# A selective-scan layer on eight cores: bank pairs held for fewer steps, sums in two batches, and the diagonal blocks of B moved in groups of 16 time steps

## The chip, the cores and the metric

The kernel runs on all 8 cores of one Trainium2 chip. Each core works on one of the 8 images, alone and with the same program; nothing passes between cores. The metric is the device time in microseconds of the slowest core.

## The reference

An image has 64 x 64 positions, so 4096 time steps, and 96 channels. The first layer widens it to 192 channels, convolves them and scans them in four directions `k`. An attention layer and an fp8 feed-forward layer follow. Only the scan matters here:

```python
x_dbl = einsum('bkdl,kcd->bkcl', xs, x_proj_weight)
dts, Bs, Cs = split(x_dbl, [DT_RANK, DT_RANK + D_STATE], axis=2)
delta = softplus(einsum('bkrl,kdr->bkdl', dts, dt_projs_weight) + dt_projs_bias)
A = -exp(A_logs)                                   # 4 directions, 192 channels, 16 states
def step(hst, inp):
    u_t, d_t, B_t, C_t = inp
    hst = hst * exp(d_t[..., None] * A) + (d_t * u_t)[..., None] * B_t[:, :, None, :]
    return hst, einsum('bkdn,bkn->bkd', hst, C_t)
_, yL = lax.scan(step, h0, (uL, dL, BL, CL))       # 4096 steps
```

So for every direction, channel and state there is a first-order recurrence over 4096 steps, driven by `delta * u * B`, decayed by `exp(delta * A)`, weighed by `C` and summed over the 16 states.

## The kernel before

**Chunks and steps.** The scan stage is 4 directions times 8 chunks of 512 time steps, 32 chunks in all. A chunk has 192 channels x 16 states = 3072 recurrences, worked off in 12 steps (`NSTEP`) of two columns `a` of 128 recurrences each. The step table `STEPS` goes through state group `pr` 0 and 1, and within each through the six channel groups `g` in the order 4, 5, 0, 1, 2, 3 (32 channels each).

**What one step needs.** ScalarE makes the decays (`decays`, L699, two exponentials). TensorE makes the drive (`fill`, 32 products in the source, L965): `du_t` (delta times u, turned so that time lies on the partitions) times `b_diag`, a block-diagonal matrix with B of each time step on its diagonal. The result stands in a pair of PSUM banks. VectorE scans it (L1265, two scans). GpSimd multiplies by C (`weigh`, L282). TensorE sums over the states by a product with `gather` (`sum_states`, L975), into banks 6 and 7 (`Y_BANK`).

**The three bank pairs.** Banks 0 to 5 are three pairs. Each fill takes one, and so do two other items of a chunk: "turn" (`turn_du`, L947: delta times u of the next chunk is transposed there) and "project" (`project`, L928 and L929: the projections of the chunk after next). The table `TAKES` says whose pair an item takes over, and so what it waits for (`pair_free`): fill 7 takes 5's pair and waits for scan 5.

**Order of work.** Each engine runs its own list in order. TensorE's is `PE_PLAN`; "late" is the last batch of sums of the chunk before, "next" are the first fills of the next chunk. `ACT_AT` and `POOL_AT` say at which step ScalarE saves the turned values, begins the softplus, and GpSimd forms delta times u. `AHEAD` puts the exponentials three steps ahead.

**Diagonal blocks of B.** B of a chunk is copied to SBUF (`copy_bc`, L648), turned (`turn_b`, L939, in the upper half of bank 7), saved (`save_bt`, L655) and written by DMA to DRAM with gaps (`store_b`, L396: 32-byte pieces onto a diagonal), in places that were zeroed once. `load_b` (L414) reads whole rows back into `b_diag`, zeros and all. `QD` is the number of time steps, that is of partitions, that one such DMA covers, and a DRAM row holds as many steps as the group has. `b_diag` is used by one state group at a time: `load_b(nx, 0)` waits until fill 5 of the running chunk is done, `load_b(nx, 1)` until fill 11 is.

**SyncE's queue.** All DMAs of the stage are issued by SyncE, in the order of `prepare(nx, then)`: delta of the next chunk to DRAM (L403, L404), `load_b(nx, 0)`, then delta (L433, 4 DMAs for each third) and C (L420, 4 DMAs for each half) broadcast back over the partitions, C and B of the chunk after next to DRAM (L386, L396), `load_b(nx, 1)`, the second half of C. A wait holds all that stands behind it.

Of the kernel before, what the change touches and what calls it, by code (L numbers as in the profile page):

```python
# [7 lines left out]
ALU = mybir.AluOpType  # L8
ACT = mybir.ActivationFunctionType
AX_X = mybir.AxisListType.X  # L10
P = 128
# [12 lines left out]
QD = 32  # L24
# [13 lines left out]
TAKES = {"turn": 0, 3: 1, 4: 2, 5: 3, 6: "turn", "project": 4, 7: 5, 8: 6, 9: 7, 10: 8, 11: "project"}  # L38
# [4 lines left out]
ACT_AT = {"du": 2, "copy": 8, "bt": 9}  # L43
POOL_AT = {"times_u": (9, 10)}

PE_PLAN = ("turn 0", "late 0", "fill 3", "turn 1", "fill 4", "late 1", "fill 5", "fill 6", "project 0", "fill 7", "project 1",
           "fill 8", "sum 0 0", "fill 9", "turn_b", "fill 10", "sum 0 1", "fill 11", "sum 1 0", "next 0", "sum 1 1", "next 1", "next 2")
# [28 lines left out]
def build(nc, io, out):  # L76
    ctx = ExitStack()
    with ctx:
# [127 lines left out]
        y_st = [cv(T) for _ in range(2)]  # L206
        f_dram = [[nc.dram_tensor("b_runs%d%d" % (par, pr), (FLEN,), F32, kind="Internal").ap() for pr in range(NPR)] for par in range(2)]
# [81 lines left out]
        BT_ROWS = slice(DHI, P)  # L289
# [8 lines left out]
        def steps(h, k):  # L298
            return slice((h * NB + k) * TB, (h * NB + k + 1) * TB)
# [5 lines left out]
        COPIES = (4, 2, 2, 2)  # L305
# [9 lines left out]
        class Chunk:  # L315
# [17 lines left out]
            def b_t(self):  # L333
                return bc_raw[self.r0:self.r0 + TB, 0:P // TB * NB * NS].rearrange("p (h k n) -> p h k n", h=2, n=NS)
# [21 lines left out]
        def _(sp):  # L356
# [22 lines left out]
            def image():  # L379

                def store_c(ch):
                    wait_apart(sp, bc_copied, ch.n(1, 1))
                    if not ch.early:
                        for pr in range(NPR):
                            wait_apart(sp, c_loaded[pr], ch.n(16 * NJ, -16 * NJ))
                    sp.dma_start(c_dram[ch.par], bc_raw[ch.d0 + NS:ch.d0 + 2 * NS, :]).then_inc(bc_stored, 16)  # L386

                def store_b(ch, pr):
# [27 lines left out]
                def spread(ch, dst, first_row, loaded):  # L416
                    wait_apart(sp, bc_stored, ch.n(16, 16))
# [17 lines left out]
                def prepare(nx, then):  # L435
                    store_delta(nx)
                    load_b(nx, 0)
# [4 lines left out]
                    if then:  # L442
                        store_c(then)
                        for pr in range(NPR):
                            store_b(then, pr)
                    load_b(nx, 1)
                    load_c(nx, 1)
                def pre(ch, nx):
# [12 lines left out]
                    for pr in range(NPR):  # L461
                        store_b(nx, pr)
# [25 lines left out]
        def _(pool):  # L488
# [10 lines left out]
            def image():  # L499
# [7 lines left out]
                def add_sums(ch):  # L507
# [3 lines left out]
                    pool.wait_ge(y_copied, y_count(COPIES, ch, COPIES[ch.kk] - 1))  # L511
# [66 lines left out]
        def _(act):  # L578
# [52 lines left out]
            def image():  # L631
# [8 lines left out]
                def copy_bc(ch):  # L640
                    act.wait_ge(pre_filled, ch.n(2, 1))
                    if not ch.first:
                        act.wait_ge(bc_stored, ch.n(16, 0))
                        for written in b_written:
                            act.wait_ge(written, ch.n(16 * NQ, 0))
                        act.wait_ge(b_turned, ch.n(1, 0))
                    r = slice(ch.d0, ch.d0 + 2 * NS)
                    act.activation(bc_raw[r, :], bank(2 * ch.made_in)[r, :], ACT.Copy).then_inc(bc_copied, 1)  # L648

                def save_bt(ch):  # L650
                    act.wait_ge(b_turned, ch.n(1, 1))
                    if not ch.first:
                        for written in b_written:
                            act.wait_ge(written, ch.n(16 * NQ, 0))
                    act.activation(ch.b_t(), bank(Y_BANK + 1)[BT_ROWS, 0:2 * NB * NS].rearrange("p (h k n) -> p h k n", h=2, n=NS), ACT.Copy).then_inc(bt_saved, 1)  # L655

# [6 lines left out]
                def pre(ch, nx):  # L663
# [7 lines left out]
                    save_bt(nx)  # L671
                    decays(ch, 2)
                def copy_sums(ch):
# [4 lines left out]
                    act.wait_ge(summed, ch.n(3, 3))  # L678
                    if ch.kk == 2:
                        act.activation(lo, bank(Y_BANK), ACT.Copy).then_inc(y_copied, 1)  # L680
                        act.activation(hi, bank(Y_BANK + 1)[0:DHI, :], ACT.Copy).then_inc(y_copied, 1)
                    else:
# [3 lines left out]
                        act.activation(y_st[1][r, :], bank(Y_BANK + 1)[0:DHI, :], ACT.Copy).then_inc(y_copied, 1)  # L686
# [805 lines left out]
```

## Time and profile before

| | us |
|---|---|
| three runs | 1314.69, 1325.8, 1337.76; median 1325.8 |
| the profiled execution's own time | 1322.21 |
| its span on the slowest core (core 4) | 1320.4 |
| spans of the eight cores | 1298.9 to 1320.4 |
| first start to last start of a scan on core 4 | 123.6 to 1122.4 |

About 2 us lie around the profiled span. Before the scan stage come loads, the input projection and the convolution; after it the normalisation, the attention and the feed-forward layer. Of the span, TensorE is busy 1141.2 us, VectorE 1084.0, GpSimd 992.8 and ScalarE 856.4; SyncE only issues DMAs and is not counted as busy on the page.

### The profile page before, as it was taken

To read this page: it belongs to the slowest core of one execution; us is meant where nothing else is said; L and a number is where in the kernel's file an instruction comes from. 1 tells how busy PE (TensorE), PEld (TensorE's weight loads), DVE (VectorE), ACT (ScalarE), POOL (GpSimd) and SP (SyncE) were. 2 spreads that over 40 slices of the span, in tenths; PEclk is the share of its full clock that TensorE was granted. 3 is DMA by queue.
4 is the path that set the end of the run, shared out by engine and by line. 5 is a ranking of instruction groups with operands and counts; after the bars stand their busy time and mean duration, and the time that the engine had idled before them with its cause. 6 is when DMAs were issued, how large, how long until landed. Compare 5 with 4: busy or idle time off the path is not lost.

```text
span 1320.4 us, 63362 instructions; the slowest of 8 cores (1298.9 to 1320.4 us)
## 1 busy us (share of the span) xinstructions
PE 1141.2 (86%) x27916; PEld 619.7 (47%) x27916; DVE 1084.0 (82%) x1123; ACT 856.4 (65%) x1325; POOL 992.8 (75%) x580
## 2 busy tenths in 40 slices
PE   6926989999989998888999988999998887799676
PEld 3404545555555554545555544555554444122363
DVE  3782988999989998888899999899899899466366
ACT  3464767777776676667776777677766654488134
POOL 2722888999998898888998888888898798135321
PEclk7966999999999999999999999999999899699855
DMA  5004555455555555554555545555555454000001
GB/s 150 1 0 111 128 153 135 130 150 142 136 150 134 133 138 128 130 129 129 130 145 137 149 129 129 129 145 146 139 151 131 119 148 108 0 1 1 0 1 48
DMA packets 142348, 145.04 MB, mean 110 GB/s; under 512 B 67599, under 2 KB 102032, under 8 KB 142076
## 3 DMA queue, kind: packets, MB, share of 16 engines
q1 hardware_dynamic: 142076, 141.00, 42.0%
q8 instruction: 221, 3.62, 1.2%
q14 instruction: 51, 0.42, 0.1%
HBM read 122.57 MB, written 18.35 MB: 107 GB/s over the span
## 4 chain that ended last, share of the span: by engine, by line
PE 55%; DVE 17%; issue 16%; POOL 6%; ACT 3%; SPq 1%; DMA 1%; POOLq 0%; DVEq 0%; ACTq 0%
PE ps L965 24%; DVE arena L1265 13%; PE ps L975 13%; PE ps L928 5%; PE ps L929 4%; PE ps L939 2%; POOL arena L282 2%; POOL arena L540 1%; ACT arena L699 1%; PE ps L1139 1%; DVE arena L268 1%; POOL arena L574 1%; DVE u_hi L1249 1%; PE ps L888 1%; PE ps L947 1%
## 5 line engine op out<-in xcount | busy, mean ns | idle before, releaser
L1265 DVE TENSOR_TENSOR_SCAN arena<-arena,ps 128x512 f32<-128x512 f32 x768 | 909.9, 1252 | 114.4 <-PE ps L965 111.1
L282 POOL TENSOR_TENSOR arena<-arena 128x1024 f32<-128x1024 f32 x384 | 759.4, 1992 | 106.5 <-DVE arena L1265 104.4
L965 PE MATMUL ps<-arena 64*32 64x128 f32 x24576 | 486.3, 282 | 97.6 <-issue 61.7
L699 ACT ACTIVATE arena<-arena,expA 128x512 f32<-128x512 f32 x768 | 485.1, 713 | 106.7 <-PE ps L975 100.8
L965 PEld LDWEIGHTS ps<-arena 64*32 64x32 f32 x24576 | 369.8, 106 | 342.9 <-issue 338.3
L975 PE MATMUL ps<-arena,gather 128*32 128x512 f32 x1536 | 270.8, 619 | 9.4 <-POOL arena L282 7.4
L662 ACT ACTIVATE arena<-ps 128x256 f32<-128x256 f32 x64 | 31.3, 491 | 123.4 <-PE ps L947 123.2
L928 PE MATMUL ps<-u_lo,xw_lo 128*128 128x512 f32 x128 | 75.0, 669 | 25.5 <-DVEq L150 25.4
L975 PEld LDWEIGHTS ps<-arena,gather 128*32 128x32 f32 x1536 | 45.9, 109 | 95.8 <-issue 81.9
L506 POOL TENSOR_TENSOR arena<-arena,u_hi 128x512 f32<-128x512 f32 x32 | 41.0, 1280 | 40.5 <-ACT arena L638 40.5
L929 PE MATMUL ps<-u_hi,xw_hi 128*128 128x512 f32 x128 | 67.6, 610 | 0.0
L574 POOL TENSOR_TENSOR arena<-arena 128x512 f32<-128x512 f32 x16 | 32.5, 2059 | 26.9 <-ACT arena L605 26.9
L545 POOL TENSOR_TENSOR arena<-arena,power 128x4 f32<-128x4 f32 x8 | 8.1, 1011 | 50.8 <-DVE arena L1314 50.8
L638 ACT ACTIVATE arena<-ps,dtb 128x512 f32<-128x512 f32 x64 | 42.0, 686 | 5.7 <-PE ps L929 5.3
L550 POOL TENSOR_TENSOR arena<-arena,power 128x4 f32<-128x4 f32 (+1 forms) x12 | 16.6, 1382 | 37.4 <-DVE arena L1353 37.3
L638 ACT ACT_TABLE_LOAD x32 | 41.1, 1283 | 1.3 <-DMA delta_rows<-arena 0.7
L699 ACT ACT_TABLE_LOAD x32 | 41.1, 1283 | 0.6
L506 POOL TENSOR_TENSOR arena<-arena,u_lo 128x512 f32<-128x512 f32 x32 | 41.3, 1289 | 0.0
L929 PEld LDWEIGHTS ps<-u_hi,xw_hi 128*128 128x128 f32 x128 | 25.4, 198 | 32.7 <-issue 32.7
L655 ACT ACTIVATE arena<-ps 64x128 f32<-64x128 f32 x32 | 8.8, 274 | 48.2 <-PE ps L939 48.1
L928 PEld LDWEIGHTS ps<-u_lo,xw_lo 128*128 128x128 f32 x128 | 20.0, 194 | 41.6 <-issue 41.6
L904 PE MATMUL ps<-arena 96*128 96x512 f32 x90 | 38.8, 592 | 0.0
(157 smaller groups left out, 950.0 us busy)
## 6 DMA issues: line engine op xcount, KB each, us to landing
arena<-delta_rows SPq DMA_DIRECT2D x384, 128.0 KB, 3.2
arena<-b_runs SPq DMA_DIRECT2D x256, 128.0 KB
arena<-c_rows SPq DMA_DIRECT2D x256, 128.0 KB, 3.2
delta_rows<-arena SPq DMA_DIRECT2D x32, 256.0 KB, 3.0
delta_rows<-arena SPq DMA_DIRECT2D x32, 128.0 KB, 3.8
b_runs<-arena SPq DMA_DIRECT2D x256, 4.0 KB, 2.0
b_runs<-arena SPq DMA_DIRECT2D x4, 512.0 KB, 5.6
arena<-in_x SPq DMA_DIRECT2D x4, 384.0 KB, 7.0
```

The lines of the kernel that those rows point to most:

```text
L282: return eng.tensor_tensor(ch.weighed(s)[:, :, flip], ch.span(s)[:, :, flip], c_row[:, :, flip], ALU.mult)
L506: pool.tensor_tensor(by_block(du[v]), in_time(t_l[v]), in_time(u_lo[:, ch.dir, cols] if v else u_hi[:, cols]), ALU.mult).then_inc(du_done, 1)
L574: pool.tensor_tensor(acc_lo[:, c, :], acc_lo[:, c, :], product[:, m % NSLOT, :], ALU.add).then_inc(added, 1)
L638: act.activation(t_l[v], bank(2 * ch.made_in + v), ACT.Softplus, bias=dtb[:, 1 - v, ch.k:ch.k + 1]).then_inc(delta_done, 1)
L662: act.activation(du_t[ch.par][:, :, d], bank(2 * ch.turned_in + v)[:, 0:NB * w].rearrange("p (k d) -> p k d", d=w), ACT.Copy).then_inc(dut ...
L699: act.activation(ch.span(s, a), delta_rep[:, g, :], ACT.Exp, scale=expA[:, ch.k, i:i + 1]).then_inc(decay_ready, 1)
L904: mm = pe.matmul(bank(c).rearrange("p (r w) -> p r w", w=W), wconv[:, t, :], xT_img[:, c * ROWS + dy:c * ROWS + dy + ROWS, dx:dx + W], sta ...
L928: pe.matmul(bank(2 * ch.made_in + v), xw_lo[:, ch.k, out], u_lo[:, ch.dir, cols], start=True, stop=False)
L929: pe.matmul(bank(2 * ch.made_in + v), xw_hi[:, ch.k, out], u_hi[:, cols], start=False, stop=True).then_inc(pre_filled, 1)
L965: mm = pe.matmul(to, du_t[ch.par][rows, k, g * CW:(g + 1) * CW], spots[rows, j, :, :], start=True, stop=True)
L975: mm = pe.matmul(bank(bk)[row:row + CW, :], gather[:, :], ch.weighed(s, a), start=(s == first_step(g) and a == 0), stop=(s == last_step(la ...
L1265: dve.tensor_tensor_scan(ch.span(s, a)[:, flip], ch.span(s, a)[:, flip], driven[:, :, a][:, flip], before, ALU.mult, ALU.add).then_inc(sca ...
```

## The change

- `TAKES`: "turn" gives its pair to fill 5 in place of 6; "project" takes it from step 3 in place of 4 and gives it to fill 9 in place of 11. `PE_PLAN`, `ACT_AT` and `POOL_AT` are set to that.
- The sums go in two batches of six steps in place of three of four. The sums of the last two channel groups are cut into two halves of 256 time steps that stand on different partitions of bank 7, so that four strips of bank 7 are used; the copies and additions behind them are cut in the same way.
- B is turned by four transposes at the start of "turn", in the unused columns of the bank of the turned `du`, for the next chunk, and saved to a buffer of its own (`b_cols`, two of them). Before, it was turned for the chunk after next by eight products. `copy_bc` now writes its rows in blocks, so that C goes to DRAM in two DMAs.
- `QD` is 16 in place of 32. The rows in DRAM are half as long, and `store_b` and `load_b` each issue 8 DMAs for a state group in place of 4. `store_b` now stands at the beginning of `prepare`, right behind `store_delta`.

```diff
-QD = 32
+QD = 16
 NQ = P // QD
-TAKES = {"turn": 0, 3: 1, 4: 2, 5: 3, 6: "turn", "project": 4, 7: 5, 8: 6, 9: 7, 10: 8, 11: "project"}
+TAKES = {"turn": 0, 3: 1, 4: 2, 5: "turn", "project": 3, 6: 4, 7: 5, 8: 6, 9: "project", 10: 7, 11: 8}
-ACT_AT = {"du": 2, "copy": 8, "bt": 9}
-POOL_AT = {"times_u": (9, 10)}
+ACT_AT = {"du": 1, "copy": 6}
+POOL_AT = {"times_u": (8, 9)}
...
+        def b_turn(ch):
+            return bank(Y_BANK + 1 if ch.first else 2 * ch.turned_in)[:, NB * DHI:NB * DHI + NB * NS]
+        Y_HI = [(slice(h * DHI, (h + 1) * DHI), slice(h * T // 2, (h + 1) * T // 2)) for h in range(2)]
...
-                    sp.dma_start(c_dram[ch.par], bc_raw[ch.d0 + NS:ch.d0 + 2 * NS, :]).then_inc(bc_stored, 16)
+                    for h in range(HALVES):
+                        sp.dma_start(c_dram[ch.par][:, h * NB * TB:(h + 1) * NB * TB].rearrange("n (k t) -> n k t", t=TB),
+                                     by_block(bc_raw[ch.d0 + NS:ch.d0 + 2 * NS, :])[:, h, :, :]).then_inc(bc_stored, 16)
...
                     for q in range(NQ):
-                        h, r0 = q * QD // TB, q * QD % TB
                         spots = bass.AP(to.tensor, to.offset + q * QD * TROW, [[TROW + RUN, QD], [QRUN, NB], [1, RUN]])
-                        sp.dma_start(spots, ch.b_t()[r0:r0 + QD, h, :, pr * RUN:(pr + 1) * RUN]).then_inc(b_written[pr], 16)
+                        sp.dma_start(spots, b_cols[ch.par][q * QD:(q + 1) * QD, :, pr * RUN:(pr + 1) * RUN]).then_inc(b_written[pr], 16)
...
                 def prepare(nx, then):
                     store_delta(nx)
+                    for pr in range(NPR):
+                        store_b(nx, pr)
                     load_b(nx, 0)
...
                     if then:
                         store_c(then)
-                        for pr in range(NPR):
-                            store_b(then, pr)
                     load_b(nx, 1)
...
                 def decays(ch, s):
                     if not ch.first:
-                        act.wait_ge(summed, ch.n(3, s // 4 - 2))
+                        act.wait_ge(summed, ch.n(NPR, pr + 1 - NPR))
...
                 def turn_b(ch):
-                    for h in range(2):
-                        for k in range(NB):
-                            at = (h * NB + k) * NS
-                            mm = pe.matmul(bank(Y_BANK + 1)[BT_ROWS, at:at + NS], bc_raw[r, steps(h, k)], ident[r, r], start=True, stop=True)
+                    for k in range(NB):
+                        mm = pe.transpose(b_turn(ch)[:, k * NS:(k + 1) * NS], bc_raw[r, k * P:(k + 1) * P], ident[r, r])
...
-                    for s in range(4 * batch, 4 * batch + 4):
+                    for s in range(NG * batch, NG * batch + NG):
                         g = STEPS[s][1]
+                        if g < NG - 2:
+                            mm = gather_rows(bank(Y_BANK)[CW * g:CW * (g + 1), :], ch.weighed(s, a), s, g)
+                        else:
+                            for rows, cols in Y_HI:
+                                row = rows.start + CW * (g - (NG - 2))
+                                mm = gather_rows(bank(Y_BANK + 1)[row:row + CW, cols], ch.weighed(s, a)[:, cols], s, g)
```

SyncE's queue, one full chunk. Before (`b_runs` are the diagonal blocks in DRAM; x is how many stand in a row):

```order
L403 DMA delta_rows<-arena 128x512
L404 DMA delta_rows<-arena 64x512
L414 DMA arena<-b_runs 32x4x256 x4
L433 DMA arena<-delta_rows 32x2x512 x4
L420 DMA arena<-c_rows 32x1024 x4
L433 DMA arena<-delta_rows 32x2x512 x8
L386 DMA c_rows<-arena 16x512
L396 DMA b_runs<-arena 32x4x8 x8
L414 DMA arena<-b_runs 32x4x256 x4
L420 DMA arena<-c_rows 32x1024 x4
```

SyncE's queue, the same chunk after:

```order
L403 DMA delta_rows<-arena 128x512
L404 DMA delta_rows<-arena 64x512
L396 DMA b_runs<-arena 16x4x8 x16
L414 DMA arena<-b_runs 16x4x128 x8
L433 DMA arena<-delta_rows 32x2x512 x4
L420 DMA arena<-c_rows 32x1024 x4
L433 DMA arena<-delta_rows 32x2x512 x8
L386 DMA c_rows<-arena 16x4x64 x2
L414 DMA arena<-b_runs 16x4x128 x8
L420 DMA arena<-c_rows 32x1024 x4
```

The writes of the blocks moved from the end of the chunk to its beginning, and a chunk has 56 DMAs in place of 39.

TensorE, from "turn" to fill 8. Before (L965 are fills, 32 products each; L975 sums; L947 turns; L928 and L929 projections):

```order
L947 MATMUL ps<-ident,arena 128x64 x4
L975 MATMUL ps<-arena,gather 32x512 x4
L965 MATMUL ps<-arena 32x128 x32
L947 MATMUL ps<-ident,arena 128x128 x4
L965 MATMUL ps<-arena 32x128 x32
L975 MATMUL ps<-arena,gather 32x512 x4
L965 MATMUL ps<-arena 32x128 x64
L928 MATMUL ps<-u_lo,xw_lo 128x512
L929 MATMUL ps<-u_hi,xw_hi 128x512
L965 MATMUL ps<-arena 32x128 x32
L928 MATMUL ps<-u_lo,xw_lo 128x512
L929 MATMUL ps<-u_hi,xw_hi 128x512
```

TensorE after, from fill 3 (the first row) to fills 7, 8 and 9 (the last); L934 and L942, the turns of B and of `du`, now stand together ahead of it:

```order
L960 MATMUL ps<-arena 32x128 x32
L968 MATMUL ps<-arena,gather 32x256 x4
L968 MATMUL ps<-arena,gather 32x512 x4
L960 MATMUL ps<-arena 32x128 x64
L968 MATMUL ps<-arena,gather 32x256 x4
L968 MATMUL ps<-arena,gather 32x512 x4
L927 MATMUL ps<-u_lo,xw_lo 128x512
L928 MATMUL ps<-u_hi,xw_hi 128x512
L960 MATMUL ps<-arena 32x128 x32
L927 MATMUL ps<-u_lo,xw_lo 128x512
L928 MATMUL ps<-u_hi,xw_hi 128x512
L960 MATMUL ps<-arena 32x128 x96
```

The first half of the projections moved one fill forward, ahead of fill 6, and both halves of the last batch of sums now stand behind fills 3 and 5.

## Rows read from the trace of the kernel before

**Rows 1.** Groups by line: busy us, mean ns | idle before, releasers.

```profile
L1265 DVE TENSOR_TENSOR_SCAN arena<-arena,ps 128x512 f32<-128x512 f32 x768 | 909.9, 1252 | 114.4 <-PE ps L965 111.1 <-ACT arena L699 2.1
L282 POOL TENSOR_TENSOR arena<-arena 128x1024 f32<-128x1024 f32 x384 | 759.4, 1992 | 106.5 <-DVE arena L1265 104.4
L965 PE MATMUL ps<-arena 64*32 64x128 f32 x24576 | 486.3, 282 | 97.6 <-issue 61.7 <-DVE arena L1265 24.1 <-DMA arena<-b_runs 9.8
L975 PE MATMUL ps<-arena,gather 128*32 128x512 f32 x1536 | 270.8, 619 | 9.4 <-POOL arena L282 7.4 <-issue 2.0
```

**Rows 2.** Line L1265: count, ns min/median/max, first and last start us.

```profile
L1265 DVE TENSOR_TENSOR_SCAN arena<-arena,ps x768: 1192/1255/1283, 123.6 to 1122.4; 128x512 f32<-128x512 f32 x192
```

**Rows 3.** Waits, all engines: us in total, times, longest.

```profile
DVE arena L1265 <- PE ps L965: 111.1, 124, 24.2
PE ps L965 <- issue: 61.7, 70, 2.2
```

**Rows 4.** Timeline of VectorE: start us, us, what.

```profile
657.44 23.57 DVE L1265 TENSOR_TENSOR_SCAN arena<-arena,ps 128x512 f32<-128x512 f32 x20 [0.55 <-PE ps L965]
```

**Rows 5.** Timeline of TensorE: one projection, fills and batches of sums.

```profile
675.38 1.13 PE L928 MATMUL ps<-u_lo,xw_lo 128*128 128x512 f32 x2
...
677.29 1.20 PE L965 MATMUL ps<-arena 64*32 64x128 f32 x64
678.42 1.91 PE L975 MATMUL ps<-arena,gather 128*32 128x512 f32 x8
680.26 1.20 PE L965 MATMUL ps<-arena 64*32 64x128 f32 x64
...
686.50 1.06 PE L975 MATMUL ps<-arena,gather 128*32 128x512 f32 x8
687.50 1.19 PE L965 MATMUL ps<-arena 64*32 64x128 f32 x64
```

**Rows 6.** Timeline of SyncE's queue, one chunk.

```profile
633.48 1.84 SPq L420 DMA_DIRECT2D arena<-c_rows  x4
635.65 0.34 SPq L403 DMA_DIRECT2D delta_rows<-arena  x1
636.04 1.21 SPq L404 DMA_DIRECT2D delta_rows<-arena  x1
641.13 2.48 SPq L414 DMA_DIRECT2D arena<-b_runs  x4
643.79 1.86 SPq L433 DMA_DIRECT2D arena<-delta_rows  x4
645.83 2.29 SPq L420 DMA_DIRECT2D arena<-c_rows  x4
648.29 5.13 SPq L433 DMA_DIRECT2D arena<-delta_rows  x8
653.69 0.31 SPq L386 DMA_DIRECT2D c_rows<-arena  x1
654.18 5.75 SPq L396 DMA_DIRECT2D b_runs<-arena  x8
660.12 3.51 SPq L414 DMA_DIRECT2D arena<-b_runs  x4
```

**Rows 7.** Single issues of SyncE by line: ns min/median/max.

```profile
L396 SPq DMA_DIRECT2D b_runs<-arena x256: 302/432/2697, 111.1 to 1062.5; - x128
...
L414 SPq DMA_DIRECT2D arena<-b_runs x256: 544/599/2106, 115.4 to 1093.2; - x128
...
L433 SPq DMA_DIRECT2D arena<-delta_rows x384: 302/427/2798, 113.0 to 1087.9; - x192
```

**Rows 8.** Waits of SyncE's queue: us in total, times, longest.

```profile
SPq L147 <- PE ps L965: 142.5, 31, 8.8
...
SPq L147 <- ACT arena L699: 18.6, 15, 2.7
SPq L147 <- POOL arena L282: 12.5, 14, 2.4
```

More of the change, by code:

```diff
@@ L42 @@
 SAVE_AT, ADD_AT = 5, 5
-ACT_AT = {"du": 2, "copy": 8, "bt": 9}
-POOL_AT = {"times_u": (9, 10)}
-PE_PLAN = ("turn 0", "late 0", "fill 3", "turn 1", "fill 4", "late 1", "fill 5", "fill 6", "project 0", "fill 7", "project 1",
-           "fill 8", "sum 0 0", "fill 9", "turn_b", "fill 10", "sum 0 1", "fill 11", "sum 1 0", "next 0", "sum 1 1", "next 1", "next 2")
+ACT_AT = {"du": 1, "copy": 6}
+POOL_AT = {"times_u": (8, 9)}
+PE_PLAN = ("turn 0", "turn 1", "fill 3", "late 0", "fill 4", "fill 5", "late 1", "project 0", "fill 6", "project 1", "fill 7",
+           "fill 8", "fill 9", "sum 0 0", "fill 10", "sum 0 1", "fill 11", "next 0", "next 1", "next 2")
 NPOOL, NWDVE = len(POOL_WEIGHS), len(DVE_WEIGHS)
@@ L206, in build @@
         y_st = [cv(T) for _ in range(2)]
+        b_cols = [cv(NB * NS).rearrange("p (k n) -> p k n", n=NS) for _ in range(2)]
         f_dram = [[nc.dram_tensor("b_runs%d%d" % (par, pr), (FLEN,), F32, kind="Internal").ap() for pr in range(NPR)] for par in range(2)]
@@ L685, in copy_sums @@
                         act.activation(y_st[0], bank(Y_BANK), ACT.Copy).then_inc(y_copied, 1)
-                        act.activation(y_st[1][r, :], bank(Y_BANK + 1)[0:DHI, :], ACT.Copy).then_inc(y_copied, 1)
+                        for rows, cols in Y_HI:
+                            act.activation(y_st[1][r, cols], bank(Y_BANK + 1)[rows, cols], ACT.Copy).then_inc(y_copied, 1)
                 def begin_softplus(ch):
@@ L702, in body @@
                     for s in range(NSTEP):
-                        for v in range(2):
-                            if nx and s == ACT_AT["du"]:
+                        if nx and s == ACT_AT["du"]:
+                            save_bt(nx)
+                            for v in range(2):
                                 save_du(nx, v)
@@ L709, in body @@
                             begin_softplus(then)
-                        if then and s == ACT_AT["bt"]:
-                            save_bt(then)
                         if s + AHEAD < NSTEP:
@@ L970, in sum_states, with gather_rows @@
                         pe.wait_ge(y_copied, y_count(COPIES, previous(ch), COPIES[previous(ch).kk]))
[L971 to L972 removed]
+                    wait_weighed(lambda eng, *w: eng.wait_ge(*w), pe, ch, NG * batch + NG - 1)
+                    def gather_rows(out, moving, s, g):
+                        return pe.matmul(out, gather[:, :], moving, start=(s == first_step(g) and a == 0), stop=(s == last_step(lambda p, q: q == g) and a == 1))
+                    for s in range(NG * batch, NG * batch + NG):
                         g = STEPS[s][1]
[L974 to L976 removed]
+                        if g < NG - 2:
+                            mm = gather_rows(bank(Y_BANK)[CW * g:CW * (g + 1), :], ch.weighed(s, a), s, g)
+                        else:
+                            for rows, cols in Y_HI:
+                                row = rows.start + CW * (g - (NG - 2))
+                                mm = gather_rows(bank(Y_BANK + 1)[row:row + CW, cols], ch.weighed(s, a)[:, cols], s, g)
                     if a == 1:
@@ L1000, in body @@
                         elif what == "late" and not ch.first:
-                            sum_states(before, 2, *at)
+                            sum_states(before, NPR - 1, *at)
                         elif what == "turn" and nx:
@@ L1009, in body @@
                             project(then, *at)
-                        elif what == "turn_b" and then:
-                            turn_b(then)
                         elif what == "next" and nx:
```

48 lines of the change are left out of this document (18 added, 30 removed).

## The prediction

> **What bounds the kernel now.** Read the groups by line first [rows 1], then where the scans lie in time [rows 2]. The scans run from 123.6 to 1122.4 us, three quarters of the span, and the change touches nothing of weight outside of them. From the first to the last of 768 scans there are 767 starts, so a chunk of 24 takes 998.8 / 767 x 24 = 31.25 us. Undisturbed, 20 scans take 23.57 us [rows 4], 1.18 each, 28.3 us for a chunk. The other 2.9 us are VectorE's waits. Nearly all of them end with a fill of TensorE: 111.1 us, of which 24.2 are the one wait at the very start [rows 3], so 86.9 / 32 = 2.7 us a chunk. GpSimd's 384 weighings of 1.99 us [rows 1] are 23.9 us a chunk and follow the scans. So the kernel is bound by VectorE, with TensorE close behind.
>
> TensorE's timeline [rows 5] shows why fills are late in the second half of a chunk: from projection to projection, fill and sums it runs without a pause. A start-to-start distance is what an item costs there. A fill costs 678.42 - 677.29 = 1.13 us, half a projection 677.29 - 675.38 = 1.91, a batch of sums on four strips 687.50 - 686.50 = 1.00, and the first batch, on only two strips, 680.26 - 678.42 = 1.84. A fill that may start when a scan ends has 2 x 1.18 = 2.36 us until it is wanted, so fill and first batch (2.97) don't fit. In addition TensorE stood still for 61.7 us with nothing to wait for that the profile shows [rows 3], 1.9 us a chunk.
>
> Then read the queue that no busy share tells of, SyncE's. The chunk shown [rows 6] has 39 issues, and their rows sum to 24.72 us. The queue's waits for work, on TensorE 142.5, ScalarE 18.6 and GpSimd 12.5 us [rows 8], are 173.6 us over 31 bodies that prepare a next chunk: **5.6 us of slack a chunk**. 24.7 and 5.6, with the small waiting instructions between, make up the 31 us. SyncE is no bound today, but it is the fourth engine within a fifth of the chunk.
>
> **What the change takes off TensorE.** With two batches of six steps each half-batch uses four strips for 512 columns and four for 256: by the rows of two against four strips, an extra 512 columns on a strip cost 0.84, so 256 cost 0.42, and a half-batch 1.42. Four of them are 5.7 us against 2 x 1.84 + 4 x 1.00 = 7.7: 2.0 us less a chunk. Turning B in four transposes is less work than in eight products, but I take nothing for it. The new order puts one stretch in the way: fill 3, sums, fills 4 and 5, sums, projection, fill 6, projection, fill 7. That is 5 x 1.13 + 2 x 1.42 + 2 x 1.91 = 12.3 us between the end of scan 1 and the start of scan 7, which lie 5 x 2.36 = 11.8 us apart. It leaves 0.5 us, and with the handovers at both ends 0.7 us of stall. Standing still for nothing (1.9 a chunk) strikes this stretch with 12.3 / 28.3 of its time, 0.8 us. So by TensorE alone a chunk would stall 1.5 us where it now stalls 2.7, a gain of 1.2 x 31 = 37 us. From step 8 on there is slack: the first sums stand behind fill 9.
>
> The copy of the sums in three pieces, the turned B saved ahead of `du` (fill 5 waits for it) and the softplus two steps earlier move ScalarE's work, whose exponentials run some steps ahead. I cost them at nothing; without that cover they would show as waits of VectorE on L698.
>
> **What the change puts on SyncE.** A chunk gets 8 more writes of the blocks (16 for 8), 8 more loads of half the size (16 for 8), and one more write of C: 17 issues. No wait is added, but everything behind an issue waits for it. The trace of before has no DMA of 16 rows and 4 runs, so I bound the price of one.
>
> Quiet rows: L433 takes 1.86 / 4 = 0.465 us an issue, L414 2.48 / 4 = 0.62, L420 1.84 / 4 = 0.46 [rows 6], L396 0.43 by its median [rows 7], with the gap behind it 0.475. The writes of 32-byte pieces cost as much as L433's loads of 128 KB, so the price goes neither by bytes nor by pieces. I take 0.475 for the 8 added writes (3.8) and L433's 0.465 for all 16 loads, because halving L414 leaves it the number of runs that L433 has: 7.4 less today's 8 x 0.62 = 5.0, so 2.5. With 0.36 for the write of C that is 6.6 us.
>
> These are quiet prices. At quiet prices the chunk shown would be 8 x 0.475 + 8 x 0.62 + 12 x 0.465 + 8 x 0.46 + 0.34 + 0.48 + 0.31 = 19.2 us, and it took 24.72, a factor 1.29: some issues take over 1 us (maxima of 2.1 to 2.8 [rows 7]). New issues will meet the same, so 6.6 x 1.29 = **8.5 us a chunk**, against 5.6 of slack. Once SyncE is late it never waits, and its own work sets the period: 2.9 us longer, 34.1 for a chunk. The place where it shows is fill 0 of the next chunk ("next 0"), which needs `b_loaded[0]`: VectorE waits once per chunk, ahead of step 0. TensorE's gain is then idle time.
>
> The sum: 31 x 2.9 = 90 us. The first chunk's drive waits for 4 writes and 4 loads more and one write of C, 9 quiet issues less the cheaper loads, about 3.5 us. From the profiled execution's 1322.2 us: 1322.2 + 90 + 3.5 = **1416 us**. The median of the runs is 3.6 us higher than the profiled execution, well within their scatter.
>
> The lower bound of SyncE's price is the quiet one: 6.6 - 5.6 = 1.0 us a chunk, 1357 us. The upper one takes the new loads at what L414 took in this chunk, (2.48 + 3.51) / 8 = 0.75, and the writes at 5.75 / 8 = 0.72: 5.8 + 6.0 + 0.4 = 12.2, 6.6 over the slack, 1530 us. I stay nearer the middle, since the halved load resembles L433.
>
> **Rivals.**
>
> 1. *Faster: an issue of half the rows is cheap.* SyncE then still waits for fill 5 and TensorE's gain counts. For it: the shortest issue of L396 and L433 is 302 ns [rows 7], and L414, the dearest, is the one with the most bytes in many runs. Against it: the medians of 427 and 432 at sizes 32 times apart. It decides at this point: the 32 issues of blocks cost now 5.75 + 5.99 = 11.7 in the chunk shown and may cost 11.7 + 5.6 - 0.4 = 16.9, which is 0.53 us each with all disturbances. Below that, 1322 + 3 - 37 = 1288 us.
> The Trainium skill, page "DMA: Bandwidth & Descriptors", section "Anatomy of one DMA — SWDGE (gpsimd) path", has about 50 ns for a sequencer's dispatch and calls the generation of descriptors small. Its path is GpSimd's, and by it 17 issues would cost 0.9 us and this rival would hold; the trace of SyncE's queue, with 430 to 620 ns an issue, speaks against it.
>
> 2. *No difference.* The price falls between: SyncE is late by a few tenths of a microsecond a chunk, or not at all, and TensorE's new stretch stalls as long as the old one did, because its slack of each fill is under the 1 to 2 us for which TensorE stands still (the longest is 2.2 [rows 3]). 1322 +- 20 us.
>
> 3. *Much slower.* The new loads keep L414's price or dearer: 1490 to 1530 us, as above.
>
> **Chances.** The forecast, 1350 to 1490 us, has 0.62; rival 3 has 0.05; rival 2 has 0.14; rival 1 has 0.19. The runs of before lie 0.9% to either side of their median, so a few per cent can be told from no change and 2% is about the limit. Faster by over 2% is 0.19, within 0.14, slower 0.67. The range of 1290 to 1490 us leaves out rival 3 and about half of rival 1.
>
> **What the profile after would show.** SyncE's waits for TensorE, 142.5 us before, fall to nearly nothing, and its timeline shows issue after issue. The 16 writes of a chunk take about 8 x 2 x 0.6 = 10 us. VectorE's idle time stands ahead of step 0, once a chunk, behind a fill that waited for a DMA of `b_runs`, and the period is about 34 us. The idle time ahead of steps 8 to 11 is gone, and some 0.7 us stand ahead of step 7. A batch of sums takes 1.4 to 1.5 us. DMA bytes fall by 16 to 17 MB (64 loads of 256 KB less), and nothing comes of it, as no wait of before is for bandwidth. I am wrong if SyncE still waits several microseconds a chunk for fill 5, if an issue of 16 rows takes about 0.3 us, or if VectorE waits for exponentials.

## The result, and the profile after

The changed kernel takes 1501.34 us (median of four runs, 1493.1 to 1510.09) against 1327.67 for the kernel before (four runs). The ratio is 1.133, with an interval of 1.128 to 1.139: 13% slower. Ratios here are taken between undisturbed executions, since the program at times runs some per cent longer with a lower granted clock on the four cores of one die (once 1358.61 us for the kernel before). The forecast was 1416 us with a range up to 1490, so the direction came and the size was almost twice as large. The profiled execution took 1502.42 us, 180.2 more than the one of before.

The page of the kernel after: busy time, the chain that ended last by engine and by line, and the groups that answer to [rows 1].

```profile
PE 1118.4 (75%) x28044; PEld 675.8 (45%) x28044; DVE 1087.1 (72%) x1124; ACT 855.1 (57%) x1356; POOL 992.2 (66%) x580
...
SPq 59%; issue 13%; PE 9%; POOL 7%; DVE 5%; DMA 3%; ACT 3%; POOLq 0%; DVEq 0%; ACTq 0%
SPq L414 21%; SPq L396 17%; SPq L433 10%; SPq L420 7%; POOL arena L283 3%; DVE arena L1263 2%; PE ps L960 2%; DMA arena<-delta_rows 1%; SPq L386 1%; POOL arena L538 1%; PE ps L968 1%; PE ps L1137 1%; SPq L404 1%; DVE arena L269 1%; POOL arena L572 1%
...
L1263 DVE TENSOR_TENSOR_SCAN arena<-arena,ps 128x512 f32<-128x512 f32 x768 | 912.0, 1253 | 284.0 <-ACT arena L698 175.8
...
L698 ACT ACTIVATE arena<-arena,expA 128x512 f32<-128x512 f32 x768 | 491.3, 713 | 467.6 <-DMA arena<-delta_rows 401.4
L960 PE MATMUL ps<-arena 64*32 64x128 f32 x24576 | 521.7, 313 | 267.2 <-DMA arena<-b_runs 151.2
...
L968 PE MATMUL ps<-arena,gather 128*32 128x256 f32 (+1 forms) x2048 | 216.7, 541 | 6.9 <-POOL arena L283 4.8
```

No engine has more work: the scans take 912.0 us (909.9 before, [rows 1]) and the sums fell from 270.8 to 216.7. But 59% of the chain is SyncE issuing DMAs, and the blocks of B alone are 38 points of that (21 the loads, 17 the writes). VectorE's idle time ahead of the scans rose from 114.4 to 284.0 us.

Where the scans lie, and who waits for whom (us in total, times, longest), answering to [rows 2, 3]:

```profile
L1263 DVE TENSOR_TENSOR_SCAN arena<-arena,ps x768: 1194/1256/1283, 125.0 to 1293.8; 128x512 f32<-128x512 f32 x192
```

```profile
ACT arena L698 <- DMA arena<-delta_rows: 401.4, 64, 14.9
...
DVE arena L1263 <- ACT arena L698: 175.8, 64, 8.0
PE ps L960 <- DMA arena<-b_runs: 151.2, 33, 12.6
DVE arena L1263 <- PE ps L960: 106.7, 79, 25.9
```

The scans now stretch over 1168.8 us in place of 998.8, and 1168.8 / 767 x 24 = 36.6 us is a chunk, 31.25 before. 170.0 of the 179.9 us by which the span grew lie here. The longest waits of SyncE's queue in the whole kernel, answering to [rows 8]:

```profile
SPq L147 <- POOLq L150: 118.5, 1, 118.5
SPq L147 <- DVEq L150: 87.9, 2, 78.5
SPq L473 <- DVE arena L1406: 70.7, 4, 48.0
SPq L147 <- ACT arena L644: 4.5, 1, 4.5
```

The first and the third lie behind the scans, and of the second 78.5 us lie ahead of them and 9.4 behind; all below the last are shorter still. The waits for fills (142.5), exponentials (18.6) and weighings (12.5) are gone. SyncE issues without a pause, as its timeline of one chunk shows; it answers to [rows 6]:

```profile
618.18 0.34 SPq L403 DMA_DIRECT2D delta_rows<-arena  x1
618.57 0.48 SPq L404 DMA_DIRECT2D delta_rows<-arena  x1
619.24 10.77 SPq L396 DMA_DIRECT2D b_runs<-arena  x16
630.19 5.38 SPq L414 DMA_DIRECT2D arena<-b_runs  x8
635.75 1.85 SPq L433 DMA_DIRECT2D arena<-delta_rows  x4
637.78 1.73 SPq L420 DMA_DIRECT2D arena<-c_rows  x4
639.70 4.79 SPq L433 DMA_DIRECT2D arena<-delta_rows  x8
644.75 0.77 SPq L386 DMA_DIRECT2D c_rows<-arena  x2
645.70 5.66 SPq L414 DMA_DIRECT2D arena<-b_runs  x8
651.54 3.34 SPq L420 DMA_DIRECT2D arena<-c_rows  x4
655.53 0.34 SPq L403 DMA_DIRECT2D delta_rows<-arena  x1
```

From L403 to the next L403 are 37.35 us, against a period of 36.6 on average. A block write costs 10.77 / 16 = 0.67 us here, a block load (5.38 + 5.66) / 16 = 0.69. The single issues, answering to [rows 7]:

```profile
L396 SPq DMA_DIRECT2D b_runs<-arena x512: 302/427/2326, 109.7 to 1253.0; - x171
```

```profile
L414 SPq DMA_DIRECT2D arena<-b_runs x512: 543/594/2197, 115.8 to 1274.1; - x171
```

**The halved load costs 594 ns at the median, the full one cost 599.** Half the rows, each half as long: a quarter of the bytes (32 KB in place of 128), the same price. The blocks' bytes as a whole are halved, as there are twice as many loads.

VectorE's timeline over the same chunk, answering to [rows 4]:

```profile
640.96 4.79 DVE L1263 TENSOR_TENSOR_SCAN arena<-arena,ps 128x512 f32<-128x512 f32 x4 [5.38 <-PE ps L960]
647.38 9.48 DVE L1263 TENSOR_TENSOR_SCAN arena<-arena,ps 128x512 f32<-128x512 f32 x8 [1.62 <-ACT arena L698]
657.36 2.45 DVE L1263 TENSOR_TENSOR_SCAN arena<-arena,ps 128x512 f32<-128x512 f32 x2 [0.50 <-PE ps L960]
660.40 11.83 DVE L1263 TENSOR_TENSOR_SCAN arena<-arena,ps 128x512 f32<-128x512 f32 x10 [0.59 <-PE ps L960]
677.12 4.79 DVE L1263 TENSOR_TENSOR_SCAN arena<-arena,ps 128x512 f32<-128x512 f32 x4 [4.89 <-ACT arena L698]
```

A chunk begins with a pause of about 5 us: here it is ended once by a fill, which had waited for `b_runs`, and once by exponentials, which had waited for delta. Over the 31 chunks behind the first, exponentials end it 26 times (136.2 us) and a fill 5 times (28.0 us). Both had waited for the same queue. Later pauses are 0.5 to 0.6 us ahead of steps 6 and 7, and one of 1.6 at step 2.

TensorE from fill 3 to fill 7 of this chunk, answering to [rows 5], and its granted clock (third from the end; before it the busy times of the engines) over the beginning and the rest of that stretch:

```profile
645.90 1.96 PE L960 MATMUL ps<-arena 64*32 64x128 f32 x64
647.79 2.79 PE L968 MATMUL ps<-arena,gather 128*32 128x256 f32 x16
650.51 2.31 PE L960 MATMUL ps<-arena 64*32 64x128 f32 x128
652.75 1.50 PE L968 MATMUL ps<-arena,gather 128*32 128x256 f32 x16
654.18 1.12 PE L927 MATMUL ps<-u_lo,xw_lo 128*128 128x512 f32 x2
```

```profile
644.00:650.50 6.50, 6.40 (x90) 3.38 (x89) 4.88 (x5) 3.95 (x9) 3.98 (x3) 0.50 0.38 95
650.50:660.20 9.70, 9.70 (x292) 5.70 (x296) 8.81 (x8) 7.74 (x15) 8.51 (x5) 0.99 0.40 110
```

By start-to-start distances fill 3 takes 1.89 us and the first sums 2.72 at a granted clock of 0.50 (1.2 GHz); the second batch takes 1.43 at 0.99 (2.4 GHz). The low stretch begins just behind a pause of 1.85 us in which TensorE waited for a scan.

### The profile page after: what moved, and what is told of

Its sections match the earlier page's. It is cut to its first block, busy times and chain, and to the rows that moved or that the text cites. A ratio compares the mean times of both kernels' runs of the same rounds, so it can differ in the third digit from the quotient of the medians.

```text
span 1500.3 us, 64193 instructions; the slowest of 8 cores (1464.5 to 1500.3 us)
## 1 busy us (share of the span) xinstructions
PE 1118.4 (75%) x28044; PEld 675.8 (45%) x28044; DVE 1087.1 (72%) x1124; ACT 855.1 (57%) x1356; POOL 992.2 (66%) x580
## 2 busy tenths in 40 slices
DMA packets 154642, 127.31 MB, mean 85 GB/s; under 512 B 80399, under 2 KB 114832, under 8 KB 154364
## 4 chain that ended last, share of the span: by engine, by line
SPq 59%; issue 13%; PE 9%; POOL 7%; DVE 5%; DMA 3%; ACT 3%; POOLq 0%; DVEq 0%; ACTq 0%
SPq L414 21%; SPq L396 17%; SPq L433 10%; SPq L420 7%; POOL arena L283 3%; DVE arena L1263 2%; PE ps L960 2%; DMA arena<-delta_rows 1%; SPq L386 1%; POOL arena L538 1%; PE ps L968 1%; PE ps L1137 1%; SPq L404 1%; DVE arena L269 1%; POOL arena L572 1%
## 5 line engine op out<-in xcount | busy, mean ns | idle before, releaser
L1263 DVE TENSOR_TENSOR_SCAN arena<-arena,ps 128x512 f32<-128x512 f32 x768 | 912.0, 1253 | 284.0 <-ACT arena L698 175.8
L698 ACT ACTIVATE arena<-arena,expA 128x512 f32<-128x512 f32 x768 | 491.3, 713 | 467.6 <-DMA arena<-delta_rows 401.4
L960 PE MATMUL ps<-arena 64*32 64x128 f32 x24576 | 521.7, 313 | 267.2 <-DMA arena<-b_runs 151.2
L960 PEld LDWEIGHTS ps<-arena 64*32 64x32 f32 x24576 | 431.6, 118 | 446.0 <-issue 442.7
L968 PE MATMUL ps<-arena,gather 128*32 128x256 f32 (+1 forms) x2048 | 216.7, 541 | 6.9 <-POOL arena L283 4.8
L968 PEld LDWEIGHTS ps<-arena,gather 128*32 128x32 f32 x2048 | 58.3, 118 | 70.9 <-issue 42.5
L928 PE MATMUL ps<-u_hi,xw_hi 128*128 128x512 f32 x128 | 66.3, 600 | 0.0
L942 PE MATMUL ps<-ident,arena 64*128 64x64 f32 (+1 forms) x256 | 41.3, 301 | 1.0 <-issue 1.0
L548 POOL TENSOR_TENSOR arena<-arena,power 128x4 f32<-128x4 f32 (+1 forms) x12 | 16.6, 1383 | 37.4 <-DVE arena L1352 37.2
L1060 PE MATMUL ps<-arena,u_lo 128*64 128x512 f32 (+3 forms) x64 | 36.9, 687 | 5.0 <-POOL arena L538 5.0
L928 PEld LDWEIGHTS ps<-u_hi,xw_hi 128*128 128x128 f32 x128 | 24.8, 194 | 31.7 <-issue 31.7
```

The lines of the kernel that those rows point to most:

```text
L698: act.activation(ch.span(s, a), delta_rep[:, g, :], ACT.Exp, scale=expA[:, ch.k, i:i + 1]).then_inc(decay_ready, 1)
L928: pe.matmul(bank(2 * ch.made_in + v), xw_hi[:, ch.k, out], u_hi[:, cols], start=False, stop=True).then_inc(pre_filled, 1)
L960: mm = pe.matmul(to, du_t[ch.par][rows, k, g * CW:(g + 1) * CW], spots[rows, j, :, :], start=True, stop=True)
L968: return pe.matmul(out, gather[:, :], moving, start=(s == first_step(g) and a == 0), stop=(s == last_step(lambda p, q: q == g) and a == 1))
L1263: dve.tensor_tensor_scan(ch.span(s, a)[:, flip], ch.span(s, a)[:, flip], driven[:, :, a][:, flip], before, ALU.mult, ALU.add).then_inc(sca ...
```

## The experiments

The theory (A) going in: SyncE's queue is the bound, by the number of its issues and by the price of the block loads, which doesn't fall with their size. The rival (B): the new order on TensorE and ScalarE is to blame. Ratios are to the kernel before, run on the same chip.

**1. The change with groups of 32 time steps.** 40 issues a chunk, all else as changed.

```diff
-QD = 16
+QD = 32
```

> The changed kernel with groups of 32 time steps again (QD = 32), all else of the change kept; SyncE has 40 issues a chunk in place of 56. Theory A (SyncE's issues set the period): SyncE needs about 36.3 - 8 x 0.61 - 6.0 = 25.4 us a chunk, waits again, and the time falls to what TensorE and VectorE allow, 1285 to 1320 us, with the waits of L698 for delta_rows and of the fills for b_runs gone. Theory B (the new order of pairs, sums and exponentials is what costs): the time stays near 1500 us.

Measured: 1344.84 us, ratio 1.018 (1.010 to 1.026), above the 1285 to 1320 of theory A. SyncE's waits are back:

```profile
SPq L147 <- ACT arena L698: 138.4, 65, 5.7
...
SPq L147 <- PE ps L960: 17.9, 15, 3.1
```

So the groups of 16 are worth about 157 of the 174 us, and the rest of the change loses about 18 (24 by the ratio, 13 to 34 by its interval) rather than winning 37. VectorE's pauses lie ahead of steps 4, 6 and 7, 0.6 to 1.0 us each. Over the scans the granted clock is 0.94 (0.98 before), and around one fill 3 (the second row below) it reads 0.50 again. In the 10.9 us ahead of it TensorE stood still for 2.8:

```profile
505.90:516.80 10.90, 8.06 (x340) 5.30 (x336) 10.49 (x10) 6.86 (x11) 10.90 (x7) 1.00 0.51 151
516.90:523.60 6.70, 6.70 (x95) 3.71 (x95) 5.49 (x5) 3.54 (x7) 4.67 (x4) 0.50 0.56 146
```

**2. The kernel before with groups of 16.** The reverse test: the old order, with 16 loads and 16 writes.

```diff
-QD = 32
+QD = 16
```

> The kernel before with groups of 16 time steps alone (QD = 16): 55 issues a chunk in place of 39. Theory A: SyncE needs 25.4 + 8 x 0.61 + 6.0 = 36.3 us a chunk, so 1322 + 31 x (36.3 - 31.25) = 1480 us, 1460 to 1510. Theory B: 1326 us, or a little less because fewer bytes move.

Measured: 1471.7 us, ratio 1.114 (1.106 to 1.122). The groups of 16 cost 144 us under the old order (150 by the ratio) and 157 under the new one. No wait of SyncE for a fill, an exponential or a weighing of the scan stage is left, and the load has the same price:

```profile
L414 SPq DMA_DIRECT2D arena<-b_runs x512: 543/594/2043, 116.5 to 1241.0; - x171
```

Under the old order delta stands ahead of the writes, and the lateness shows elsewhere: VectorE's pauses lie ahead of steps 6 and 7 (3.5 and 1.8 us a chunk), mostly behind fills that waited for the second load of blocks.

```profile
PE ps L965 <- DMA arena<-b_runs: 151.6, 33, 13.3
```

Theory A holds in both directions; B has the 18 to 24 us that are left.

**3. One DMA for each broadcast in place of four.** C and delta in one DMA a piece, 42 issues a chunk; the source pattern gets an outermost dimension of 4 that picks the rows of states.

```diff
-for j in range(NJ):
-    sp.dma_start(dst[j * CW:(j + 1) * CW, :], rows[j:j + 1, :].to_broadcast([CW, 2 * T])).then_inc(loaded, 16)
+src = bass.AP(rows.tensor, rows.offset, [[2 * T, NJ], [0, CW], [1, 2 * T]])
+sp.dma_start(dst, src).then_inc(loaded, 16)
```

> The changed kernel (groups of 16), but C and delta are broadcast over the partitions by one DMA each where there were four; delta goes to DRAM in 3 DMAs in place of 2, with two rows of a pair side by side. Same bytes, 42 issues a chunk in place of 56. Theory A with a price per issue: SyncE needs 36.3 - 14 x 0.53 = 28.9 us or a bit more, since the larger issues may cost 0.5 to 0.6 each; the time falls to 1300 to 1340 us. If an issue's price goes by its bytes or rows instead, SyncE needs what it needed and the time stays at 1470 to 1500 us. Theory B: 1500 us.

The writes of delta were changed too: three DMAs, whose DRAM side has an outermost dimension of 2.

Measured: 1803.25 us, ratio 1.366 (1.356 to 1.376), far from what was expected. The row of the scan stage shows a DMA share of 0.25, where the changed kernel has 0.42 over its scans, for the same bytes:

```profile
128.00:1610.00 1482.00, 967.07 (x27250) 605.34 (x27250) 928.35 (x788) 706.18 (x1133) 892.26 (x493) 0.79 0.25 81
```

The Trainium skill, page "DMA: Bandwidth & Descriptors", section "Why a DMA increments its semaphore by 16 and not by 1", says that a DMA uses the largest number of engines up to 16 that divides the slowest dimension of both patterns; for the broadcasts here that is 4. The trace agrees: by its DMA records exactly 4 packets are in flight for 40% of this stretch and 16 or more for under 1%, where the changed kernel has 16 or more for 20% of its own. The broadcasts are late, and issues behind them get long, as the two writes of C show:

```profile
728.08 6.01 SPq L386 DMA_DIRECT2D c_rows<-arena  x2
```

```profile
ACT arena L700 <- DMA arena<-delta_rows: 619.0, 96, 18.4
```

The two writes of C took 0.77 us in the kernel after and 6.01 here. This run says nothing on the number of issues, since it changed another thing at the same time; experiment 5 asks again.

**4. The block load as one run on both sides.** The number of DMAs, bytes and waits stay. Each partition is filled with one run of the length of the row, so the blocks stand in the wrong places.

```diff
-sp.dma_start(b_diag[pr][rows, :, at:at + QRUN], runs.rearrange("p (k w) -> p k w", w=QRUN)).then_inc(b_loaded[pr], 16)
+sp.dma_start(b_both[rows, pr * NB * PITCH:pr * NB * PITCH + TROW], runs).then_inc(b_loaded[pr], 16)
```

> The changed kernel, but load_b writes its rows in one contiguous run per partition, without placing the four blocks (so the drives, and the output, are of wrong values; the same bytes move, in the same number of DMAs, and all waits stand). It measures why an issue of L414 takes 0.59 us and the others 0.43. If it is because the two sides differ in shape (contiguous rows against four runs): L414 falls to 0.43, SyncE saves 16 x 0.165 = 2.6 us a chunk, and the time falls by 80 us to about 1420. If it is something of reading DRAM or of this size, the time stays at 1500 us. Theory B: 1500 us in either case.

Measured: 1414.54 us, ratio 1.070 (1.062 to 1.077), 87 us less than the change.

```profile
L414 SPq DMA_DIRECT2D arena<-b_runs x512: 311/420/2100, 116.8 to 1180.5; - x171
```

The median fell from 594 to 420 ns: 0.174 x 512 = 89 us. With a gap of some 0.045 it is the 0.465 us that the prediction had put on the load, and the time is near the 1416 that came of it. What makes L414 dear is neither rows nor bytes but that each DRAM row, one run, is spread over four runs of a partition. Four runs alone don't do it: a block write (L396, 16x4x8) has as many pieces on either side, and costs 427 ns.

**5. Fewer issues, same bytes.** The first two thirds of delta come in 4 DMAs of 256 KB in place of 8 of 128; 52 issues a chunk.

```diff
-pair = delta_dram[ch.par][2 * CW * i:2 * CW * (i + 1), :].rearrange("(g c) t -> c g t", c=CW)
+g0, g1 = (0, 4) if i == 1 else (4, 6)
+groups = delta_dram[ch.par][CW * g0:CW * g1, :].rearrange("(g c) t -> c g t", c=CW)
```

> The changed kernel (groups of 16), but the first two thirds of delta are loaded together, by 4 DMAs of 256 KB in place of 8 of 128 KB; the same bytes, spread over the DMA engines as before, 52 issues a chunk in place of 56. Theory A: an issue has a price of its own, so 4 x 0.52 = 2.1 us a chunk go and the time falls by 31 x 2.1 = 65 us to about 1436 us. If the price of an issue goes by its bytes: 1500 us. And if fewer, larger transfers were what made the run with one DMA per broadcast slow (1803 us), this one is slower than 1501 too; if that was its spreading over 4 engines only, it is not.

Measured: 1442.03 us, ratio 1.093 (1.087 to 1.098): 59 us less for 128 issues fewer, 0.46 us each; 1436 was expected.

```profile
L436 SPq DMA_DIRECT2D arena<-delta_rows x256: 308/432/1715, 114.9 to 1199.4; - x128
```

Half of these 256 issues carry 256 KB and half 128; apart, their medians are 428 and 432 ns. In the changed kernel an issue of 128 KB costs 427 and one of the 2 KB of a block write 427. The time of an issue goes by the DMA and its shape, not by its bytes.

**6 to 9. The 18 us that are left with groups of 32.** All four start from experiment 1. Experiments 6 and 9 move the second half of the projections behind fill 7 and the second sums ahead of fill 5; 6 also moves the first sums ahead of fill 3. Experiment 7 does fill 2 twice, meant to keep TensorE from standing still ahead of fill 3; 8 has the order of 6 and the second fill.

```diff
 e1: "fill 3", "late 0", "fill 4", "fill 5", "late 1", "project 0", "fill 6", "project 1", "fill 7"
 e6: "late 0", "fill 3", "fill 4", "late 1", "fill 5", "project 0", "fill 6", "fill 7", "project 1"
 e9: "fill 3", "late 0", "fill 4", "late 1", "fill 5", "project 0", "fill 6", "fill 7", "project 1"
```

> The changed kernel with groups of 32 and another order on TensorE: late 0 ahead of fill 3, late 1 ahead of fill 5, and the second half of the projections behind fill 7 in place of ahead of it. Theory C1 (groups of 32 left the stretch fill 3 to fill 7 as the bound, with 1.0 us of idle time ahead of step 6 and 0.65 ahead of step 7): that stretch loses 1.9 us, the waits ahead of steps 6 and 7 go, and the time falls from 1345 by up to 31 x 1.2 = 37 us to about 1308 us. Theory C2 (TensorE's granted clock, 0.94 in the scan stage against 0.98 to 0.99 before, is what costs): the order alone changes less, 1330 to 1345 us, and the clock stays low just after the turns.

> The changed kernel with groups of 32, and TensorE works fill 2 of the next chunk off twice (the same products into the same pair, so the values are the same), where it would else stand still ahead of the turns. Theory C2 (the pause there lowers the granted clock for the next 3.4 us or more, which makes fills and sums of steps 3 to 4 late): the clock in the stage rises from 0.94 to 0.97 or more, the idle time ahead of step 4 falls, and the time falls by 10 to 20 us to about 1330 us. Theory C1: 1345 us or a few more.

> Both of the two edits: the other order and fill 2 of the next chunk worked off twice, groups of 32. If both causes are real and add up: about 1295 us, faster than the kernel before by over 2%. If only the order matters, as with the order alone; if only the clock matters, as with the double fill alone.

> The changed kernel with groups of 32 and a third order on TensorE: fill 3, late 0, fill 4, late 1, fill 5, project 0, fill 6, fill 7, project 1. The order tried before it took away the idle time ahead of steps 6 and 7, but left 1.1 us a chunk ahead of step 3, since fill 3 stood behind late 0. If that wait is a matter of order alone: it goes, 31 x 1.0 = 30 us less, of which the stretch to fill 6 gives back 10: 1300 us. If late 0 is late in itself (it waits for GpSimd's last weighing, and the granted clock is low there): the wait moves from step 3 to step 4, and the time is 1315 to 1325 us.

| | us | ratio |
|---|---|---|
| 6, new order | 1322.31 | 1.000 (0.997 to 1.004) |
| 7, fill 2 twice | 1383.14 | 1.050 (1.044 to 1.055) |
| 8, both | 1375.95 | 1.042 (1.036 to 1.047) |
| 9, other new order | 1321.4 | 1.006 (1.001 to 1.011) |

The time of 6 lies between its two cases, 9 is within its second one, and 7 and 8 are far slower than any of theirs. Both orders win back about what experiment 1 lost, and no more. VectorE's pauses ahead of steps 6 and 7, 0.96 and 0.57 us a chunk in experiment 1, are 0.24 and 0.02 in 6, which has 1.48 ahead of step 3 instead, and 0.54 and 0 in 9. So the place where fill 7 is late was seen rightly. The second fill 2 failed. It put 1.1 us of work on TensorE ahead of fill 3 and hardly lifted the clock: granted were 0.95 from 150 to 1150 us, and 0.94 in experiment 1. But it didn't take the pause away either: in the 8 us ahead of the turns TensorE stood still for 2.0 us at the median in experiment 1 and for 3.1 in 7. So whether work in that pause would raise the clock was not tested. That the low clock around fill 3 costs something is plain from the durations; what would raise it stays open.

**10. Groups of 64.** 32 issues a chunk, twice the block bytes of experiment 1.

```diff
-QD = 16
+QD = 64
```

> The changed kernel with groups of 64 time steps: 2 writes and 2 loads a state group, 32 issues a chunk, and twice the bytes of B of the groups of 32 (1 MB a state group). Theory A (issues, and not bytes, bound the groups of 16): SyncE has slack as with groups of 32, and the time is TensorE's, 1335 to 1355 us as with groups of 32. If bytes matter as well: the DMA share rises from 0.52 to 0.65, transfers land later, and the time rises above 1360 us.

Measured: 1461.7 us, ratio 1.107 (1.101 to 1.113), 117 us slower than experiment 1, so outside theory A and in the case that bytes matter as well, although SyncE has less to do and waits more (207.6 us for exponentials, 148.4 for fills). TensorE is late, and it waits for nothing that the profile shows:

```profile
DVE arena L1263 <- PE ps L960: 237.7, 171, 24.8
PE ps L960 <- issue: 186.1, 125, 5.8
```

In experiment 1 that second row reads

```profile
PE ps L960 <- issue: 89.2, 81, 2.7
```

and the block loads don't appear among TensorE's waits but for the 11.3 us at the very start. The DMA share of the stretch from 125 to 1100 us is 0.63 against 0.52. That transfers land later, as that case had it, is no wait of TensorE here.

**11 and 12. The merged delta loads where SyncE has slack:** the edit of experiment 5 on experiment 9 and on the kernel before.

> As the third order with groups of 32, and the first two thirds of delta loaded together (4 issues a chunk less). Theory A: SyncE waits several us a chunk with groups of 32, so 4 issues less are worth nothing, and the time is that of the third order alone, within 0.5%. If SyncE's lateness still matters there: 10 to 20 us less.

> The kernel before, with the first two thirds of delta loaded together: 35 issues a chunk in place of 39, the same edit that took 59 us off the changed kernel. Theory A: SyncE has 5.6 us of slack a chunk here, so the edit is worth nothing: 1318 to 1332 us. If an issue costs wherever it stands: 1322 - 60 = 1265 us.

Measured: 11 is 1364.62 us, ratio 1.035 (1.030 to 1.040), 43 slower than 9. 12 is 1340.8 us, ratio 1.016 (1.011 to 1.021). For both no loss was expected. TensorE's standing still, in 11 and then in 12:

```profile
PE ps L963 <- issue: 138.0, 82, 4.7
```

```profile
PE ps L968 <- issue: 86.4, 102, 2.7
```

The standing still rose from 92.4 to 138.0 us (9 to 11), from 61.7 to 86.4 (before to 12) and from 89.2 to 186.1 (1 to 10): 46, 25 and 97 us, where the times rose by 43, 21 and 117. In each of the three the transfers were made larger, and in 10 the bytes of the blocks were doubled as well. But the total alone doesn't set the time, and it doesn't need larger transfers to rise: experiment 6 has 109.3 us of it and is level with the kernel before, which has 61.7; from 1 to 7 it rose to 123.9 and the time by 38 with the same DMAs; from 6 to 8 it stayed at 109 and the time rose by 54. In 11 the exponentials wait 120.7 us for delta as well, but VectorE waits for exponentials for only 6.7.

## Why the prediction was wrong in size and right in kind

**SyncE as the bound: right.** Its waits fell to nothing, the chunk's period is its own work, and 1, 2, 4 and 5 each change that work and move the time with it.

**The step that failed** is "I take 0.475 for the 8 added writes (3.8) and L433's 0.465 for all 16 loads, because halving L414 leaves it the number of runs that L433 has". The load kept its 594 ns. With 0.62 for each of the 16, the loads add 5.0 quiet us where I had 2.5. The missing 2.5, times 1.29, are 3.2 us a chunk, 99 us in all, more than the whole miss. The disturbance and the slack weren't exact either, and erred the other way: with the right price the prediction's own sum gives (3.8 + 5.0 + 0.36) x 1.29 - 5.6 = 6.2 us a chunk over today's 31.25, so 37.4 and a time of about 1518 us, where 36.4 to 36.6 and 1502.4 were measured. (In the chunk shown after, the rows sum to 35.1 us. The quiet prices give 16 x 0.475 + 16 x 0.62 + 12 x 0.465 + 8 x 0.46 + 0.34 + 0.48 + 2 x 0.36 = 28.3, so the factor is 1.24 there.) The load was also taken for half the size, and has a quarter of the bytes; that changes nothing in the sum. Before choosing I had noted that the price goes "neither by bytes nor by pieces", and then let a number of runs decide. The row nearest to a halved L414 was L414 itself. The case that came is rival 3, which had the chance 0.05; its rule, loads at the old price, was the plain reading of [rows 6, 7].

The miss adds up as follows. The first chunk took 42.8 us, 32 before; the others (1168.8 - 42.8) / 743 x 24 = 36.4. Against 34.15 that is 2.2 x 31 = 69 us. The first scan starts 1.4 us later and the first chunk is 10.8 longer, 12.2 in place of the 3.5 of the forecast, which gives 8.7; the part behind the scans gives 8.5. Together this is 86 of the 86.4 us between 1416 and 1502.4. That experiment 4, with a load at 0.465, came within 2 us of 1416 is then luck in part, as the terms left out and the disturbance taken too high offset each other. The first chunk paid for 8 writes of the second state group that stand ahead of delta's second third; the wait of 5.65 us for exponentials stands in its third step. The part behind the scans has the same work at a lower granted clock, in rows of that stretch after and before:

```profile
1295.00:1500.30 205.30, 166.25 (x640) 74.66 (x640) 108.55 (x246) 103.33 (x160) 59.53 (x51) 0.73 0.03 8
```

```profile
1123.70:1320.40 196.70, 159.68 (x624) 72.08 (x624) 107.37 (x244) 102.93 (x160) 59.28 (x50) 0.77 0.03 9
```

Why the clock is lower there wasn't tried.

**The place of the pause: right, what ends it: wrong.** It stands ahead of step 0, once a chunk, about 5 us. The fill behind `b_runs`, as forecast, ends it in 5 chunks of 31; in the other 26 it is exponentials behind delta, which I had costed at nothing: the sign of being wrong "if VectorE waits for exponentials" came true (175.8 us). ScalarE's own work is not the cause. Delta's loads stand in SyncE's queue behind 16 writes and 8 loads, and a queue that is late is late for everybody behind it.

**TensorE.** A batch of sums takes 1.43 us at full clock, as worked out (1.42), and the pauses ahead of step 7 came (0.5 to 0.6 us after, 0.7 forecast). What failed is the gain of 37 us that rival 1 rested on: with SyncE free (experiment 1) it is a loss of 18 to 24. The stretch from fill 3 was costed at full clock, and fill 3 and the first sums run at half of it: 1.89 + 2.72 where 1.13 + 1.42 were taken, 2.1 us in such a chunk. By the granted clock over the 4.5 us from fill 3 on, such are 15 of the last 30 chunks of the kernel after and 13 of those of experiment 1. TensorE's standing still, carried over at 61.7 us, is 89.2 there. How the loss divides between the two and the order stays open.

**Bytes.** They fell by 17.7 MB, from 145.04 to 127.31 (16 to 17 forecast), and no gain is seen from it, as said. But the reason given, that no wait of before is for bandwidth, was too easy: in experiments 10 to 12 larger transfers went with lost time which hardly any wait for data reports.

**The 50 ns beside rival 1.** The Trainium skill, page "DMA: Bandwidth & Descriptors", section "Anatomy of one DMA — SWDGE (gpsimd) path", has about 50 ns of dispatch for a DMA that GpSimd issues. The DMAs of this stage are SyncE's, and its trace has 302 ns for the shortest issue of a block write and 427 to 594 at the medians: the figure doesn't carry over to this queue. Rival 1 fell with the price of the load.

## What to carry to other kernels

Count the issues of each DMA queue a period and multiply them by the price of that same line, with its disturbance: a queue that never waits is the bound, however idle all engines look. Halving a DMA halves nothing of its issue; take the old price until a row shows another, and look at whether both sides have the same runs, since that was worth 0.17 us here. And don't expect a gain from merging DMAs where the queue has slack: it made this kernel slower in both cases tried, and groups of 64, with fewer DMAs and more bytes, in a third.

## What the runs showed of the hardware

- An issue on SyncE costs 427 to 432 ns at the median for 2, 128 and 256 KB. It costs 594 ns where one run of DRAM goes to four runs of a partition with 16 rows (32 KB), 599 with 32 rows (128 KB), and 420 with 16 rows and one run on both sides.
- With broadcasts whose source has an outermost dimension of 4, 4 packets were in flight for 40% of the stage at a DMA share of 0.25, and two issues behind them took 6.01 us in place of 0.77.
- TensorE's standing still for nothing rose with larger transfers in three pairs (61.7 to 86.4, 92.4 to 138.0, 89.2 to 186.1 us), and once without them (89.2 to 123.9). By the DMA records of these traces, such a pause ends 1.4 us at the median after a fetch of instructions has landed, and the fetches themselves take 1.1 to 1.2 us at the median with small and large transfers alike. So the fetches seem to start late. That larger transfers hold them up is argued from this, not shown.
- The granted clock fell to 0.50 around fill 3, behind a pause of TensorE of about 2 us, in about half of the chunks. A second fill ahead of it left such a pause in place, and the clock over the stage at 0.95 against 0.94.

No version tried beats the kernel before; experiments 6 and 9 are level with it.
